# Patch sums from rows of cells added in pairs, and a bias added by VectorE

### Which function is being tuned?

```python
parts = [x] + [_shift2d(x, HALF * s[2], HALF * s[0]) for s in shifts]   # the image and 4 diagonal shifts by 8
xc = jnp.concatenate(parts, axis=1)
...
mu = patches.mean(axis=-1, keepdims=True)
var = patches.var(axis=-1, keepdims=True)
xn = (patches - mu) * jax.lax.rsqrt(var + LN_EPS) * ln_gamma + ln_beta
return jnp.einsum('bnp,dp->bnd', xn, W) + b
```

### What does the change do?

A patch takes rows 2i - 1 to 2i + 2 of the cells. VectorE now adds the two inner rows and the two outer rows of each patch row (`inner`, `outer`) and TensorE takes 32 matmuls over them in place of 64. GpSimd copies the outer rows of the first and last patch row, of which only one exists. All windows of the third channel now stand ahead of the sum products. The bias comes as a full tile, and VectorE adds it where it copied before. Two steps of VectorE change places: the low weights of the third channel go ahead of the channel sums, and the copy of the low embedding goes ahead of the statistics.

```diff
         ws = sb("ws", [P, CH, 8, 2 * DIM], F32R)
         gb = sb("gb", [P, CH * 10, 2])
-        brow = sb("brow", [1, DIM + P])
+        brow = sb("brow", [P, DIM])
...
 
             return slice(h * HCELLS, (h + 1) * HCELLS)
 
+        sums = [v.rearrange("p (h r q) -> p h r q", h=2, r=ROWS) for v in (xsum[:], xsq[:, 1])]
+        inner, outer = ([xsq[:, c, part * HCELLS:(part + 1) * HCELLS].rearrange("p (h i q) -> p h i q", h=2, i=GRID)
+                         for c in (2, 0)] for part in range(2))
+
         LAST = UNITS - 1
         last_pt_banks = [bank[5], bank[0], bank[1]]
 
...
             pool.wait_ge(d_cn, 16)
             nc.gpsimd.tensor_copy(mk[:, 0:P], cn[:, C_ID:C_ID + P])
             nc.gpsimd.tensor_copy(mk[:, P:P + 2 * MOST], cn[:, C_MASK:C_IMG]).then_inc(pool_filled, 1)
+
+            pool.wait_ge(channel_sums, 2)
+            for v in range(2):
+                for i, r in ((0, 2), (GRID - 1, ROWS - 3)):
+                    e = nc.gpsimd.tensor_copy(outer[v][:, :, i], sums[v][:, :, r])
+            e.then_inc(edge_rows, 1)
 
             pool.wait_ge(patch_sums, 1)
             for b in range(3):
...
                 centre_add(c)
             dve.wait_ge(pixels_squared, 2)
             first_square = mark(nc.vector.tensor_tensor(xsq[:, 1], xsq[:, 0], xsq[:, 1], ALU.add))
+            inner_low(CH - 1)
             after(first_sum)
             nc.vector.tensor_tensor(xsum[:], xsum[:], xin[:, 2], ALU.add).then_inc(channel_sums, 1)
             dve.wait_ge(pixels_squared, 3)
             after(first_square)
             nc.vector.tensor_tensor(xsq[:, 1], xsq[:, 1], xsq[:, 2], ALU.add).then_inc(channel_sums, 1)
-            inner_low(CH - 1)
+
+            dve.wait_ge(channel_sums, 2)
+            for v in range(2):
+                nc.vector.tensor_tensor(inner[v], sums[v][:, :, 0:ROWS:2], sums[v][:, :, 1:ROWS:2], ALU.add)
+                nc.vector.tensor_tensor(outer[v][:, :, 1:GRID - 1], sums[v][:, :, 1:ROWS - 4:2],
+                                        sums[v][:, :, 4:ROWS - 1:2], ALU.add).then_inc(row_pairs, 1)
 
             dve.wait_ge(weight_sums, 1)
             nc.vector.tensor_copy(rows[:], bank[4][:, 0:DIM]).then_inc(weight_sums_out, 1)
...
             dve.wait_ge(weight_sums_spread, 1)
 
             nc.vector.tensor_scalar(wmean[:], bank[4][:, 0:DIM], cn[:, C_MEAN:C_MEAN + 1], None, ALU.mult)
-            m_rep = mark(nc.vector.tensor_copy(bmrep[:], bank[4][:, DIM:2 * DIM]))
+            m_rep = mark(nc.vector.tensor_tensor(bmrep[:], bank[4][:, DIM:2 * DIM], brow[:], ALU.add))
+
+            def embed_low(i):
+
+                dve.wait_ge(embed_summed, i + 1)
+                nc.vector.tensor_copy(by_image(eT[:, 1], i), patch_major(bank[2 * i + 1])).then_inc(embed_low_out, 1)
+
+            embed_low(0)
 
             dve.wait_ge(patch_means, 1)
             sp_ = bank[6][:, 0:2 * TILES].rearrange("p (t k) -> p k t", k=2)
...
             after(m)
             nc.vector.tensor_scalar(st[:, 2, :], st[:, 5, :], 0.0, LN_EPS, ALU.max, ALU.add).then_inc(variances_ready, 1)
 
-            def embed_low(i):
-
-                dve.wait_ge(embed_summed, i + 1)
-                nc.vector.tensor_copy(by_image(eT[:, 1], i), patch_major(bank[2 * i + 1])).then_inc(embed_low_out, 1)
-
-            embed_low(0)
             dve.wait_ge(patch_rstd, 1)
             m = mark(nc.vector.tensor_scalar(st[:, 6, :], st[:, 3, :], cn[:, C_TOK:C_TOK + 1],
                                              cn[:, C_NTOK:C_NTOK + 1], ALU.mult, ALU.add))
...
                 if first + n == len(later):
                     mm.then_inc(embed_summed, 1)
 
-            last_channel(range(0, 4))
+            last_channel(range(0, 8)).then_inc(embed_summed, 1)
 
             pe.wait_ge(dve_filled, 2)
-            pe.wait_ge(channel_sums, 2)
-            planes = [v.rearrange("p (h r q) -> p h r q", h=2, r=ROWS) for v in (xsum[:], xsq[:, 1])]
-            for n, a in enumerate((1, 0, 3, 2)):
+            pe.wait_ge(row_pairs, 2)
+            pe.wait_ge(edge_rows, 1)
+            for n, pairs in enumerate((inner, outer)):
                 for ih in range(2):
                     for g in range(4):
                         half = g % 2
-                        w = C_ONE if a in (0, 3) else C_W0 + half
-                        mm = pe.matmul(patches(bank[5 + ih][32 * g:32 * g + 1, :], a), cn[:, w:w + 1],
-                                       moving(planes[g // 2], a, half, ih), start=(n == 0), stop=(n == 3),
-                                       tile_position=(0, 32 * g))
+                        w = C_W0 + half if n == 0 else C_ONE
+                        mm = pe.matmul(bank[5 + ih][32 * g:32 * g + 1, 0:HALF].rearrange("p (i q) -> p i q", i=GRID),
+                                       cn[:, w:w + 1], pairs[g // 2][:, ih, :, 8 * half:8 * half + 8 * GRID],
+                                       start=(n == 0), stop=(n == 1), tile_position=(0, 32 * g))
             mm.then_inc(patch_sums, 1)
-            last_channel(range(4, 6))
 
             pe.wait_ge(d_cn, 16)
             pe.wait_ge(weight_sums_out, 1)
-            pe.wait_ge(d_misc, 32)
             pe.matmul(bank[4][:, 0:DIM], cn[:, C_SELW:C_SELW + P], rows[:], start=True, stop=True)
-            pe.matmul(bank[4][:, DIM:2 * DIM], cn[:, C_SELB:C_SELB + P], rows[:], start=True, stop=False)
-            pe.matmul(bank[4][:, DIM:2 * DIM], brow[:, DIM:DIM + P], brow[:, 0:DIM],
-                      start=False, stop=True).then_inc(weight_sums_spread, 1)
-            last_channel(range(6, 7))
+            pe.matmul(bank[4][:, DIM:2 * DIM], cn[:, C_SELB:C_SELB + P], rows[:], start=True,
+                      stop=True).then_inc(weight_sums_spread, 1)
             pe.wait_ge(patch_sums_out, 2)
             for t in range(TILES):
                 mm = pe.matmul(bank[6][0:rows_of(t), 2 * t:2 * t + 2], stT[:, tokens_of(t)], cn[:, C_SELS:C_SELS + 2],
                                start=True, stop=True)
             mm.then_inc(patch_means, 1)
-            last_channel(range(7, 8)).then_inc(embed_summed, 1)
 
             def embed_token(u):
 
...
     cls[:, 0] = a["cls_tok"].reshape(DIM)[:P]
     cls[:DIM - P, 1] = a["cls_tok"].reshape(DIM)[P:]
 
-    lnb = np.zeros((1, DIM + P), np.float32)
-    lnb[0, :DIM] = a["L0_tok_b"]
-    lnb[0, DIM:] = (np.arange(P) % SEQ < NPATCH) & (np.arange(P) < MOST)
+    lnb = np.zeros((P, DIM), np.float32)
+    lnb[(np.arange(P) % SEQ < NPATCH) & (np.arange(P) < MOST)] = a["L0_tok_b"]
 
     lw = np.zeros((P, L_N), np.float32)
```

More of the change, by code:

```diff
@@ L221, in vit_tower @@
         patch_sums = sem("patch_sums")
+        row_pairs = sem("row_pairs")
+        edge_rows = sem("edge_rows")
         patch_means = sem("patch_means")
```

### Where does the old version spend its time?

The page is one execution under the profiler, slowest core; times in us unless marked ns, Lnnn a source line. Parts: engine busy times, 40 slices in busy tenths (PEclk is TensorE's granted clock), DMA queues, the critical chain, the costliest instruction groups (busy, mean ns, idle before and its releaser), DMA issues.

```text
span 150.6 us, 4166 instructions
## 1 busy us (share of the span) xinstructions
PE 132.5 (88%) x1626; PEld 108.6 (72%) x1626; DVE 99.4 (66%) x319; ACT 79.1 (53%) x208; POOL 30.1 (20%) x53
## 2 busy tenths in 40 slices
PE   6896999999999889799988898897979799797880
PEld 2376989857999777678777776786767778676770
DVE  2379999931456596979797984764939485583220
ACT  3799997301101243838393746447474745745230
POOL 6005700001311231353434521020111110000000
PEclk9999999999999999999999999999999999999997
DMA  4999950000000000000000000000000000000000
GB/s 141 363 410 416 443 248 0 4 0 0 2 4 2 0 4 0 0 4 0 4 0 0 7 0 4 0 2 4 0 2 4 17 4 22 1 11 16 27 23 15
DMA packets 2933, 8.31 MB, mean 55 GB/s; under 512 B 529, under 2 KB 1122, under 8 KB 2786
## 3 DMA queue, kind: packets, MB, share of 16 engines
q1 hardware_dynamic: 2770, 7.66, 13.2%
q10 hardware_dynamic: 144, 0.39, 1.0%
HBM read 7.59 MB, written 0.45 MB: 53 GB/s over the span
## 4 chain that ended last, share of the span: by engine, by line
PE 60%; ACT 16%; DVE 10%; issue 6%; POOL 3%; DMA 3%; ACTq 0%; POOLq 0%; DVEq 0%
PE pso L975 9%; PE ppt L975 6%; PE ppt L1251 5%; PE ppt L1242 5%; ACT pT L532 4%; ACT xsq L506 4%; PE pso L1223 3%; PE bank L1134 3%; DMA gb<-in_tokgb 3%; PE bank L1042 2%; PE bank L1302 2%; PE bank L1135 2%; PE bank L1139 2%; PE ppt L1268 2%; PE bank L1127 2%
## 5 line engine op out<-in xcount | busy, mean ns | idle before, releaser
L532 ACT ACTIVATE pT<-ppt 111x768 f32<-111x768 f32 (+1 forms) x11 | 8.9, 810 | 13.5 <-PE ppt L1242 13.5
L975 PE MATMUL pso<-xh,ws 128*128 128x240 f32 (+1 forms) x72 | 13.6, 295 | 1.8 <-DVE ws L643 1.2
L506 ACT ACTIVATE xsq<-pso,cn 111x192 f32<-111x192 f32 (+1 forms) x32 | 11.3, 422 | 5.5 <-PE pso L1139 2.6
L975 PE MATMUL ppt<-xh,ws 128*128 128x240 f32 (+1 forms) x72 | 13.4, 293 | 0.0
L975 PEld LDWEIGHTS pso<-xh,ws 128*128 128x128 f32 x72 | 10.4, 189 | 4.0 <-issue 3.8
L1251 PEld LDWEIGHTS ppt<-xsq,pT 111*64 111x64 f32 (+1 forms) x288 | 9.4, 137 | 4.7 <-ACT pT L532 4.0
L1251 PE MATMUL ppt<-xsq,pT 111*64 111x51 f32 (+1 forms) x288 | 10.8, 225 | 1.9 <-ACT pT L532 1.7
L355 POOL TENSOR_TENSOR mv<-mv,cn 111x1 f32<-111x1 f32 (+1 forms) x12 | 6.6, 547 | 26.9 <-DVE mv L731 26.8
L1302 PE MATMUL bank<-lws,oT 96*111 96x192 f32 (+1 forms) x48 | 10.2, 333 | 0.8 <-ACT oT L542 0.8
L975 PEld LDWEIGHTS ppt<-xh,ws 128*128 128x128 f32 x72 | 10.5, 189 | 0.1
L525 ACT ACTIVATE pr<-pr 128x666 f32<-128x666 f32 (+1 forms) x11 | 7.8, 707 | 4.6 <-DVE pr L795 4.6
(11 more groups left out here) (193 smaller groups left out, 356.5 us busy)
## 6 DMA issues: line engine op xcount, KB each, us to landing
lws<-in_lw SPq DMA_DIRECT2D x1, 2124.0 KB, 14.7
xin<-in_x SPq DMA_DIRECT2D x6, 336.0 KB, 6.3
win<-in_tokw SPq DMA_DIRECT2D x3, 576.0 KB, 7.8
win<-in_tokw SPq DMA_DIRECT2D x2, 384.0 KB, 7.9
win<-in_tokw ACTq DMA_DIRECT2D x1, 384.0 KB, 3.6
cn<-in_con SPq DMA_DIRECT2D x1, 363.5 KB, 8.0
out<-hid SPq DMA_DIRECT2D x4, 83.2 KB
out<-hid SPq DMA_DIRECT2D x2, 55.5 KB
```

The lines of the kernel that those rows point to most:

```text
L506: e = nc.scalar.activation(vs[0:n, u % 3, :, i, 0:HD], bank[7][0:n, 0:DIM].rearrange("p (h d) -> p h d", d=HD), ACT.Copy, scale=cn[0:n, C_ ...
L532: nc.scalar.activation(pT[0:n].rearrange("p (y g) q -> p y g q", y=2), ppt[0:n, :, 0:3 * P].rearrange("p y (g q) -> p y g q", q=SLOT), ACT ...
L975: mm = pe.matmul(patches(bank[2 * ih + b0], a), weights(c, k, part), moving(v[:, c], a, half, ih), start=opens, stop=closes, skip_group_ch ...
```

### How long did it take before?

| | before |
|---|---|
| median of 3 runs | 152.48 us (152.3 to 155.07) |
| profiled execution: time, span | 152.38 us, 150.6 us |
| TensorE matmuls | 132.5 us busy (88%) |
| VectorE | 99.4 us busy (66%) |
| ScalarE | 79.1 us busy (53%) |
| GpSimd | 30.1 us busy (20%) |

### Did it help?

Run time went down by 0.73%.

| | before | after |
|---|---|---|
| median of 6 runs | 152.47 us | 151.54 us |
| profiled execution: time, span | 152.38 us, 150.6 us | 151.05 us, 149.3 us |
| TensorE matmuls busy | 132.5 us | 130.7 us |
| VectorE busy | 99.4 us | 102.2 us |
| GpSimd busy | 30.1 us | 32.6 us |

The ratio of the times is 0.9927, with a 95% interval of 0.9907 to 0.9947: the change gains 1.1 us (0.8 to 1.4).

The account below looks back on a forecast made before the run. The prediction took TensorE to set the pace in the embedding: 2.2 us of products removed, 0.3 us given back by the copies of the sums, about 1.8 us gained, all reaching the end; 150.7 us, range 149.8 to 151.8.

Parts of the forecast that it names:

- Work removed: TensorE in the embedding: halved sum products take off 1.7 us and the dropped bias product 0.52 us, together 2.2 us.
- Additions hidden: VectorE's pairs, about 2.6 us of additions, come near 32.4 us; TensorE, in its windows until 33.2, should not wait.
- The way to the other side: Each strided pair addition costs a whole plane, 6.2 us for four; TensorE idles 2.7 us and the time is 153.3 us.
- the steps up to the means: TensorE's windows, sums, selections and means: copies of the sums give back 0.3 us; means end near 37.15, 1.8 us earlier.
- The chain behind the means: First token comes 2.6 us after the means; filling windows end sooner, so this chain sets the gain, about 1.8 us.
- the whole lead reach the end: From the first token to the kernel's end: all of the roughly 1.8 us gained should remain.

### Why was the prediction right in its direction and too large in its size?

**Main cause of the outcome.** The change takes 1.62 us of sum products and 0.52 us of bias product out of TensorE's run up to the first token's statistics. The new order puts four more windows ahead of the sums, so that TensorE does not stand while VectorE and GpSimd make the pairs; it gives back 0.75 us. Neither half brings the gain. With the new order alone (64 products and the bias product put back) the first token, counted from the start of the last windows, came 0.63 us later than before; with the new work alone in the old order TensorE stood 2.20 us ahead of the sums and the token came 0.06 us earlier; with both, 1.41 us earlier (11.90 us in place of 13.31). The time of the kernel fell by 1.1 us (0.8 to 1.4), not 1.4, because VectorE pauses 0.35 us longer ahead of one later step.

**Work removed: right.** The forecast said 1.7 us off the sums and 0.52 off the bias. The sums went from 3.67 to 2.05 us. With the bias product put back alone the first token came 0.41 us later. The forecast left out that the bias now comes as a tile of 96 KB instead of 1.2 KB; the last windows started at 28.23 us with it and 28.28 before, so no cost of it shows.

**Additions hidden: right, in one part by luck.** VectorE's pair additions were forecast to end near 32.4 us, ahead of TensorE at 33.2; they ended at 32.65 us, and TensorE came at 33.38. The forecast did not weigh GpSimd's copies of the edge rows (the outer rows of the first and last patch row). These four copies of 112 elements took 3.05 us, longer than all additions on VectorE (2.87 us from the first to the next step), and ended at 32.80 us. That they were in time was not forecast.

**The way to the other side: not met.** The forecast's bad case had every pair addition cost as much as a whole plane, 1.54 us; they took 0.69 to 0.93.

**First term mis-sized: the steps up to the means.** The forecast had the means end at 37.15 us; they ended at 37.55. (Its own terms, copies of the sums done at 36.1 and 0.98 us of means, make 37.1.) The eight windows were priced as twice the first four, 4.88 us, and took 5.09, since the last four are 288 columns wide and the first four 240. So the copies, for which the means wait, ended at 36.27 instead of 36.1. The means were taken at 0.98 us and took 1.22. The selections too were taken at 0.7 us and took 0.85, but they ended with the copies, at 36.28, so that this set nothing further. Selections and means grew because the window ahead of each had hidden the first 0.29 us of their weight loads: with the windows put back to their old places they again took 0.66 and 0.98 us. So the means came 1.43 us earlier, not 1.8.

**The chain behind the means: right.** The forecast gave 2.6 us from the means to the first token and said that this chain, and not the filling windows, sets the gain. It took 2.58 us, and TensorE stood 0.72 us ahead of the transposes. Three products put into that wait left the transposes 14.50 us behind the windows' start, against 14.49 without them, and did not raise the time. So TensorE, 88% busy over the whole kernel, is not the bound at this place, and its total of matmuls alone does not set the time.

**The step that failed: the forecast had the whole lead reach the end ("all of which should reach the end").** A quarter of it did not. It was 1.46 us until 81 us and 1.12 us from 82.19 us on, where VectorE paused ahead of the rotary step of the sixth tile of tokens, though TensorE's last product for it had ended at 81.72: 0.51 us idle, 0.16 in the kernel before. Four tiny VectorE instructions added to the kernel before, with nothing else changed, brought the same 0.51 us, and from the first token to the last addition it then took 105.92 us in place of 105.55. Four VectorE instructions taken from the changed kernel brought that stretch from 105.92 to 105.50 us. So the pause comes with a VectorE program that is four instructions longer, not with what the additions do. At no other step from the first token on did VectorE's lead move by more than 0.04 us, so the shorter program shows no such pause elsewhere. Together: 1.8 forecast, less 0.4 ahead of the means, less 0.35 for the pause, is about 1.1.

What would make an engine pause at a fixed place of its program? The Trainium skill, page "Runtime: NRT & Kernel Launch", section "Instruction fetch mechanics", says that an engine's instructions come in blocks of 16 KiB, 256 instructions each, and that crossing a block's end is "mostly hidden". That the 0.35 us here came with four instructions more and went with four fewer agrees with it; that a block's end lies at this place, or why the shorter program has no such pause in the open, is not shown by any run.

### What carries over to other kernels?

Work moved from the engine that sets the pace to another one is free only while the other one has a head start: here the additions fit because four windows were put between the sums of the channels and the sum products, and without that reordering the same work brought the first token 0.06 us. Price each step by its own width and by what stands ahead of it: the weight loads of the means were hidden beside a window, and when it moved the step took 1.22 us in place of 0.98. When a lead made early does not reach the end, subtract the two traces instruction by instruction: here a single step of the difference showed where 0.35 us went.

### What did the runs show of the hardware that was not expected?

- The pause of 0.35 us on VectorE came at the same rotation in each of the five kernels whose VectorE program has the four instructions more, the three without them had none, and the stretch from the first token to the last addition was 0.34 to 0.42 us longer in the five.
- GpSimd took 0.76 us for a copy of 112 elements in two stretches (3.05 us for four); VectorE added 672 elements in 0.86 us beside it.
- The landing of the inputs (the load of the image that was waited for ended at 6.88 us in one profile and at 7.57 in another) moved the start of the last windows between 28.04 and 29.28 us from profile to profile, as much as the whole gain.
